# A 64-row matmul of a shared expert's down product is given 128 rows, of which 64 are zeros

## The chip, the cores and the metric

The kernel runs on one core of a Trainium2 chip. The metric is the device time of one execution in microseconds (us); lower is better. The core has a matrix engine (PE in the profile, with its weight loads shown apart as PEld), a vector engine (DVE), a scalar engine (ACT), a general engine (POOL) and a queue engine for transfers (SP).

## What is computed

The reference is one transformer layer in float32 on 2048 tokens of width 512: a cross-attention block, and then a mixture-of-experts network. Only the second matters here:

```python
y_routed = ...                                   # 64 experts, top 6 of each token, at most 384 tokens each
def _shared_swiglu(x, wg, wu, wd):
    return jax.nn.silu(x @ wg.T) * (x @ wu.T) @ wd.T
return y_routed + _shared_swiglu(hidden_states, sh_gate, sh_up, sh_down)
```

The shared expert has 704 hidden columns; `sh_down` maps these 704 back to 512. It is applied to all 2048 tokens.

## The kernel before

**Items.** After the attention phase the program works through 80 *items*. Items 0 to 15 are the shared expert: 8 blocks of 256 tokens, two items for each block, an even one (the first 384 hidden columns, three chunks of 128) and an odd one (the remaining 320: two chunks of 128 and one of 64). Items 16 to 79 are the 64 routed experts (352 hidden columns each: chunks of 128, 128 and 96). The first items and the last two are written out, the others run in a loop. After them a short loop serves the experts that got more than 256 tokens.

**Precision.** Each float32 operand is cut into a high part (`*_hi`, rounded by ACT) and a low part (`*_lo`, the rest, by DVE), and each product is made of three: high times high, high times low, low times high.

**The merged chunk.** The third chunk of an odd shared item has 64 hidden columns, and the code calls it `merged`. Its gate and up columns share one 128-wide product. In the down product, too, two of its three parts share one matmul: `h_hi` stands twice, in rows 0 to 63 and 64 to 127, and `d_lo` holds the low part of the weights in rows 0 to 63 and the *high* part in rows 64 to 127. So high times low and high times high are one matmul over 128 rows. The third part, `h_lo` times `d_hi`, is a matmul over rows 0 to 63 alone.

**Order on PE.** In each item's slot PE does three gate-and-up chunks (`gate_up`, L2481, for the merged chunk L2476), and at the end `down(it - 1)` (L2499), the down product of the item before. A down product has two halves of 128 tokens (`k`); an even shared item has 9 matmuls of 512 columns in each half (18 in all), an odd one 8 (16 in all), the last of each half being the 64-row one. Four transposes of the next tokens (L2458) stand between some chunks: after an odd shared item's down product PE does 48 gate-and-up matmuls before it comes to transposes, after an even one's 24. The engine takes its instructions in the order written, and `down` waits for `h_lo` of all three chunks.

**Order on DVE.** In each slot DVE does `mix` (L2382, silu times up, gives `h`) and `rest` (L2387, gives `h_lo`) for each chunk, and `cut_d` (L2272, L2273) where the item has weights of its own. Side work of the last attention tiles is mixed in at named points; in slots 6 to 11 it makes the rows (`group_weights`) of the table that says which token goes to which expert. POOL scatters those rows to the table (L464), SP loads the table back, and in slot 12 DVE reads it (`read_table`, L2372) before it does that item's `mix`.

The row count of a matmul in the down product is set here:

```python
m = 2 * SH_REST if merged(it, c) and h is B.h_hi else rows_of_chunk(it, c)
```

`SH_REST` is 64, and `rows_of_chunk` gives 64 for the merged chunk and 128 for the other chunks of shared items.

Of the kernel before, what the change touches and what calls it, by code (L numbers as in the profile page):

```python
# [14 lines left out]
F32 = mybir.dt.float32  # L15
# [16 lines left out]
NF = 3  # L32
# [25 lines left out]
SH_REST = P // 2  # L58
# [1867 lines left out]
def merged(it, c):  # L1926

    return it.shared and it.half == 1 and c == NF - 1


def rows_of_chunk(it, c):
    if it.shared:
        return SH_REST if merged(it, c) else P
    return FCH[c][1]
# [80 lines left out]
def item_blocks(nc, B, S, A, ins, table, hbuf, x1d, out):  # L2015
# [63 lines left out]
    def slots_of(it, routed):  # L2079
        return routed[:, bass.ds(it.expert * CB, nb)]  # L2080
# [26 lines left out]
    def chunk(item, c, back):  # L2107

        n = c - back
        return item + n // NF, n % NF  # L2110
# [258 lines left out]
    def vector_program(dve, thirds, side):  # L2369
        def read_table():  # L2370
            dve.wait_ge(S.tab_in, 16)
            dve.tensor_copy(B.ids[:], B.slots[:, :, 0]).then_inc(S.ids_made, 1)  # L2372
            dve.tensor_copy(B.w[:], B.slots[:, :, 1]).then_inc(S.w_made, 1)

        def mix(it, c):
            m = rows_of_chunk(it, c)
            dve.wait_ge(sg_ready.sem, sg_ready.value(it.e, c + 1))
            j, n = chunk(it, c, 2)
            if j.exists:
                dve.wait_ge(h_hi.sem, h_hi.value(j.e, n + 1))  # L2380
            b = (it.half * NF + c) % 2
            dve.tensor_tensor(B.h[0:m, b, 0:W], B.sg[0:m, b, 0:W], gu_banks(it, c)[1], ALU.mult).then_inc(h_ready.sem, 1)  # L2382

        def rest(it, c):
            m = rows_of_chunk(it, c)
            dve.wait_ge(h_hi.sem, h_hi.value(it.e, c + 1))
            dve.tensor_tensor(B.h_lo[0:m, it.half, c, 0:W], B.h[0:m, (it.half * NF + c) % 2, 0:W],  # L2387
                                      B.h_hi[0:m, it.half, c, 0:W].bitcast(F32), ALU.subtract).then_inc(h_lo.sem, 1)

        def shared_results(b):  # L2390

            dve.wait_ge(y_in[b % 2].sem, y_in[b % 2].value(b // 2, 16))
            for k in range(nb):
                dve.wait_ge(y_ready.sem, y_ready.value(b, k + 1))
                dve.tensor_tensor(B.y[:, b % 2, k, :], ps[:, Y0 + k % 2, :], B.y[:, b % 2, k, :],
                                  ALU.add).then_inc(y_taken.sem, 1)

        def slot(it, at):
            if it.known and it.e == SH_ITEMS - 4:
                read_table()  # L2400
            if not it.shared:
                if not it.known or it.e >= SH_ITEMS + 2:
                    dve.wait_ge(y_taken.sem, y_taken.value((it - 2).rows, nb))
                if it.known and it.e == SH_ITEMS:
                    dve.wait_ge(S.w_made, 1)
                dve.tensor_copy(B.wsl[:, it.half, 0:nb], slots_of(it, B.w)).then_inc(w_ready.sem, 1)
            turned = turned_in(it)
            ends = not (it + 1).exists
            at("start")
            cut_gu(dve, it + 1, 0, False)  # L2410
            if ends:
                thirds["dve_gu"](dve, FIRST, 0)
            at("gate")
            mix(it, 0)
            if 0 in turned[0]:
                cut_x(dve, turned[1], 0, False)
                cut_x(dve, turned[1], 1, False)
            rest(it, 0)
            cut_gu(dve, it + 1, 1, False)
            if ends:  # L2420
                thirds["dve_gu"](dve, FIRST, 1)
            mix(it, 1)
            at("middle")
            if 1 in turned[0]:
                cut_x(dve, turned[1], 2, False)
                cut_x(dve, turned[1], 3, False)
            rest(it, 1)
            if ends:
                thirds["dve_x"](dve, FIRST)
            cut_d(dve, it, False)  # L2430
            mix(it, 2)
            rest(it, 2)
            if it.known and it.half == 0 and 1 <= it.turn <= TOKEN_BLOCKS:
                shared_results(it.turn - 1)
            at("end")

        def after(it):
            thirds["dve_gu"](dve, FIRST + 1, 0)
            thirds["mix"](dve, FIRST)
            thirds["dve_gu"](dve, FIRST + 1, 1)  # L2440
            thirds["dve_x"](dve, FIRST + 1)
            thirds["dve_d"](dve, FIRST)

        drive(dve, slot, after, side)

    def transpose_chunk(pe, it, c):
# [14 lines left out]
    def tensor_program(pe, thirds, side):  # L2461
        many = []

        def gate_up(it, c):
            x_p = it.rows_parity
            if c == 0:
                pe.wait_ge(gu_lo.sem, gu_lo.value(it.weights, 2))
                pe.wait_ge(xt_lo.sem, xt_lo.value(it.rows, DC))
            j, n = chunk(it, c, sets)
            if j.exists:  # L2470
                pe.wait_ge(h_ready.sem, h_ready.value(j.e, n + 1))
            steps = [(w, x, d) for w, x in ((B.gu_hi, B.xt_hi), (B.gu_hi, B.xt_lo), (B.gu_lo, B.xt_hi))
                     for d in range(DC)]
            if merged(it, c):
                for i, (w, x, d) in enumerate(steps):
                    last = pe.matmul(ps[:, GU0 + c % sets, 0:W], merged_columns(w, it, d), x[:, x_p, d, 0:W],  # L2476
                                     start=i == 0, stop=i == len(steps) - 1)
            else:
                for half in range(2):
                    for i, (w, x, d) in enumerate(steps):  # L2480
                        last = pe.matmul(gu_banks(it, c)[half], gu_columns(w, it, half, d, c), x[:, x_p, d, 0:W],  # L2481
                                         start=i == 0, stop=i == len(steps) - 1)
            last.then_inc(gu_ready.sem, 1)

        def down(it):
            if not it.exists:
                return
            p = it.half
            begins, ends = not it.shared or it.half == 0, not it.shared or it.half == 1
            pe.wait_ge(d_lo.sem, d_lo.value(it.weights, 1))  # L2490
            pe.wait_ge(h_lo.sem, h_lo.value(it.e, NF))
            for k in range(nb):
                if begins and not (it.known and it.e == 0):
                    pe.wait_ge(y_taken.sem, y_taken.value(it.rows - 1, k + 1))
                steps = [(h, w, c) for h, w in ((B.h_hi, B.d_hi), (B.h_hi, B.d_lo), (B.h_lo, B.d_hi))
                         for c in range(NF) if not (merged(it, c) and h is B.h_hi and w is B.d_hi)]
                for i, (h, w, c) in enumerate(steps):
                    m = 2 * SH_REST if merged(it, c) and h is B.h_hi else rows_of_chunk(it, c)
                    last = pe.matmul(ps[:, Y0 + k % 2, :], h[0:m, p, c, k * P:(k + 1) * P], w[0:m, p, c, :],  # L2499
                                     start=begins and i == 0, stop=ends and i == len(steps) - 1)  # L2500
                if ends:
                    last.then_inc(y_ready.sem, 1)
            if not ends:
                last.then_inc(half_done.sem, 1)

        def slot(it, at):
            turned = turned_in(it)
            gate_up(it, 0)
            at("chunk0")
            if 0 in turned[0]:  # L2510
                transpose_chunk(pe, turned[1], 0)
                transpose_chunk(pe, turned[1], 1)
            gate_up(it, 1)
            at("chunk1")
            if 1 in turned[0]:
                transpose_chunk(pe, turned[1], 2)
                transpose_chunk(pe, turned[1], 3)
            if not (it + 1).exists:
                thirds["rows_turned"](pe, FIRST)
            gate_up(it, 2)  # L2520
            at("chunk2")
            down(it - 1)

        def after(it):
            pe.wait_ge(h_ready.sem, h_ready.value(it.e, 1))
            thirds["gate_up"](pe, FIRST, 0)
            pe.wait_ge(h_ready.sem, h_ready.value(it.e, 2))
            thirds["gate_up"](pe, FIRST, 1)
            thirds["rows_turned"](pe, FIRST + 1)
            many.append(thirds["how_many"](pe))  # L2530
            down(it)
            pe.wait_ge(h_ready.sem, h_ready.value(it.e, NF))

        drive(pe, slot, after, side)
        return many[0]
# [413 lines left out]
```

## Time and profile before

| | us |
|---|---|
| median of 3 runs | 1743.47 |
| lowest and highest of them | 1742.65 and 1744.8 |
| the profiled execution, span from its first to its last instruction | 1742.8 |
| PE busy in it | 1683.7 (97%) |
| DVE busy | 1088.6 (62%) |
| ACT busy | 1030.9 (59%) |
| POOL busy | 771.8 (44%) |

The profiled execution has no time of its own beside its span; the median of the timed runs is 0.7 us above that span. The mean granted clock of PE over it is 0.987 of full speed. The shared items lie between about 625 and 850 us of the span, the routed experts between 850 and 1700.

### The profile page before, as it was taken

What the parts mean: (1) busy time and instruction counts of PE and PEld (TensorE: products, weight loads), DVE (VectorE), ACT (ScalarE), POOL (GpSimd) and SP (SyncE); (2) the same over time, 40 slices, a digit from 0 to 9 for tenths busy, and PEclk for the clock granted to TensorE, in tenths of its full rate; (3) what the DMA queues carried; (4) which work ended last, traced back from release to release, by engine and by line L of the source; (5) the groups of instructions that cost most, each with busy time, mean ns of one, the idle gap of its engine ahead of it and who ended that gap; (6) DMA issues with size and microseconds to landing.
All of it is one profiled execution on the core that took longest, in us unless ns stands there. A gap on an engine that the chain in (4) does not pass through costs nothing.

```text
span 1742.8 us, 35871 instructions
## 1 busy us (share of the span) xinstructions
PE 1683.7 (97%) x11782; PEld 1533.6 (88%) x11782; DVE 1088.6 (62%) x2157; ACT 1030.9 (59%) x1875; POOL 771.8 (44%) x719
## 2 busy tenths in 40 slices
PE   4799999999999999999999999999999999999996
PEld 3588888888888888989999999999999999999995
DVE  7555566777677665343666666666666666666666
ACT  4557766665646452223566666666666666666665
POOL 6513212334323320242255555565555555655555
PEclk9889999999999999999999999999999999999998
DMA  5533433433322532312577777777777777777776
GB/s 199 168 102 94 115 112 94 116 91 108 93 82 80 179 110 87 123 38 89 184 231 227 213 210 231 220 212 211 230 220 211 207 224 227 217 209 222 236 199 184
DMA packets 148634, 287.71 MB, mean 165 GB/s; under 512 B 29230, under 2 KB 66350, under 8 KB 139328
## 3 DMA queue, kind: packets, MB, share of 16 engines
q1 hardware_dynamic: 115584, 236.05, 41.8%
q0 software_dynamic: 32960, 50.51, 13.9%
q8 instruction: 50, 0.82, 0.2%
q14 instruction: 40, 0.33, 0.1%
HBM read 241.83 MB, written 64.52 MB: 176 GB/s over the span
## 4 chain that ended last, share of the span: by engine, by line
PE 88%; issue 3%; ACT 3%; DVE 2%; POOL 1%; DMA 1%; POOLq 1%; DVEq 1%; ACTq 0%; SPq 0%
PE ps L2481 36%; PE ps L2499 19%; PE ps L1470 8%; PE ps L1478 5%; PE ps L1451 4%; PE ps L2458 4%; PE ps L1441 3%; PE ps L1467 2%; PE ps L1493 2%; PE ps L1426 1%; PE ps L2476 1%; PE ps L2822 1%; ACT prob L1138 0%; ACT L1138 0%; ACT L1199 0%
## 5 line engine op out<-in xcount | busy, mean ns | idle before, releaser
L2217 POOL DMA_INDIRECT out<-y,ids_s x128 | 206.5, 1614 | 302.6 <-issue 163.4
L2481 PE MATMUL ps<-xt_hi,gu_hi 128*128 128x256 f32 (+1 forms) x1856 | 303.5, 285 | 0.6 <-issue 0.6
L2481 PE MATMUL ps<-xt_lo,gu_hi 128*128 128x256 f32 (+1 forms) x1856 | 289.9, 278 | 0.0
L2481 PE MATMUL ps<-xt_hi,gu_lo 128*128 128x256 f32 (+1 forms) x1856 | 289.3, 278 | 0.0
L2256 DVE TENSOR_TENSOR gu_lo<-raw_gu,gu_hi 128x1408 fp32r<-128x1408 f32 (+2 forms) x132 | 214.5, 1625 | 112.4 <-ACT gu_hi L2253 108.1
L1138 ACT ACTIVATE prob<-ps 128x512 f32<-128x512 f32 x256 | 152.3, 597 | 185.0 <-PE ps L1451 172.7
L2481 PEld LDWEIGHTS ps<-xt_hi,gu_hi 128*128 128x128 f32 (+1 forms) x1856 | 250.6, 181 | 9.0 <-issue 2.9
L2481 PEld LDWEIGHTS ps<-xt_lo,gu_hi 128*128 128x128 f32 (+1 forms) x1856 | 244.5, 181 | 0.0
L2481 PEld LDWEIGHTS ps<-xt_hi,gu_lo 128*128 128x128 f32 (+1 forms) x1856 | 244.2, 181 | 0.0
L2197 POOL DMA_INDIRECT xg<-h_rows,ids_g x128 | 189.6, 1481 | 115.0 <-POOL ids_g L2192 50.6
L2313 ACT ACTIVATE h_hi<-h 128x256 fp32r<-128x256 f32 (+1 forms) x240 | 100.5, 419 | 223.9 <-DVE h L2382 221.1
L1470 PE MATMUL ps<-v_main,prob 128*128 128x33 f32 x1536 | 208.0, 273 | 0.0
L661 DVE TENSOR_REDUCE nmax<-ps 128x2 fp32r<-128x992 f32 x128 | 152.2, 1189 | 69.5 <-PE ps L1441 59.1
L1470 PEld LDWEIGHTS ps<-v_main,prob 128*128 128x128 f32 x1536 | 193.8, 193 | 0.0
L2304 ACT ACTIVATE sg<-ps 128x256 f32<-128x256 f32 (+1 forms) x240 | 91.1, 379 | 156.8 <-PE ps L2481 106.8
L2253 ACT ACTIVATE gu_hi<-raw_gu 128x1408 fp32r<-128x1408 f32 (+2 forms) x132 | 180.8, 1370 | 0.0
L464 POOL DMA_INDIRECT slot_table<-rows,slot x96 | 95.7, 997 | 135.5 <-DVEq L1095 107.3
L2499 PE MATMUL ps<-d_hi,h_lo 128*128 128x512 f32 (+2 forms) x480 | 140.5, 398 | 0.0
L2382 DVE TENSOR_TENSOR h<-sg,ps 128x256 f32<-128x256 f32 (+1 forms) x240 | 99.2, 413 | 63.2 <-ACT sg L2304 55.4
L2499 PE MATMUL ps<-d_lo,h_hi 128*128 128x512 f32 (+1 forms) x480 | 137.3, 394 | 0.0
L2499 PE MATMUL ps<-d_hi,h_hi 128*128 128x512 f32 (+1 forms) x464 | 134.9, 397 | 0.0
L2387 DVE TENSOR_TENSOR h_lo<-h,h_hi 128x256 fp32r<-128x256 f32 (+1 forms) x240 | 101.0, 421 | 49.4 <-ACT h_hi L2313 47.5
(316 smaller groups left out, 3007.0 us busy)
## 6 DMA issues: line engine op xcount, KB each, us to landing
raw_gu<-in_w_gu SPq DMA_DIRECT2D x70, 1408.0 KB
raw_d<-in_w_d SPq DMA_DIRECT2D x70, 512.0 KB
raw_d<-in_w_d SPq DMA_DIRECT2D x70, 192.0 KB
qs<-qk_rows SPq DMA_DIRECT2D x192, 64.0 KB, 2.2
ks<-qk_rows SPq DMA_DIRECT2D x192, 64.0 KB, 2.1
xa<-in_x SPq DMA_DIRECT2D x16, 256.0 KB, 2.9
qk_rows<-k_hi SPq DMA_DIRECT2D x16, 256.0 KB, 2.2
qk_rows<-k_lo SPq DMA_DIRECT2D x16, 256.0 KB, 2.5
```

Of the source, the lines that this page charges most:

```text
L661: dve.tensor_reduce(nmax[:, n % 2, t, 0], ps[:, SCB:SCB + 2, 0:MAIN], AX, ALU.max, negate=True)
L1138: act.activation(prob[:, n % 2, c, :], ps[:, STB + c % 2, :], ACT.Exp).then_inc(prob_ready.sem, 1)
L1470: last = pe.matmul(ps[:, POB, o:o + HD + 1], prow[:, c, :], v_main[:, b % 2, c, h, :], start=False, stop=c == T - 2)
L2197: pool.indirect_dma_start(out=B.xg[:, p, k, :], out_offset=None, in_=hbuf, in_offset=bass.IndirectOffsetOnAxis(B.ids_g[:, p, k:k + 1], 0), ...
L2217: pool.indirect_dma_start(out=out, out_offset=bass.IndirectOffsetOnAxis(B.ids_s[:, p, k:k + 1], 0), in_=B.y[:, p, k, :], in_offset=None, b ...
L2253: eng.activation(hi, raw, ACT.Copy).then_inc(gu_hi.sem, 1)
L2256: eng.tensor_tensor(lo, raw, hi.bitcast(F32), ALU.subtract).then_inc(gu_lo.sem, 1)
L2313: act.activation(B.h_hi[0:m, it.half, c, 0:W], B.h[0:m, (it.half * NF + c) % 2, 0:W], ACT.Copy).then_inc(h_hi.sem, 1)
L2382: dve.tensor_tensor(B.h[0:m, b, 0:W], B.sg[0:m, b, 0:W], gu_banks(it, c)[1], ALU.mult).then_inc(h_ready.sem, 1)
L2387: dve.tensor_tensor(B.h_lo[0:m, it.half, c, 0:W], B.h[0:m, (it.half * NF + c) % 2, 0:W], B.h_hi[0:m, it.half, c, 0:W].bitcast(F32), ALU.su ...
L2481: last = pe.matmul(gu_banks(it, c)[half], gu_columns(w, it, half, d, c), x[:, x_p, d, 0:W], start=i == 0, stop=i == len(steps) - 1)
L2499: last = pe.matmul(ps[:, Y0 + k % 2, :], h[0:m, p, c, k * P:(k + 1) * P], w[0:m, p, c, :], start=begins and i == 0, stop=ends and i == len ...
```

## The change

The matmul of `h_lo` with `d_hi` in the merged chunk runs over all 128 rows, as the other matmul of that chunk does. For this rows 64 to 127 of `h_lo` and `d_hi` at the merged chunk's place must hold zeros; DVE writes them once, at the end of slot 0. No later instruction of a shared item writes there: `rest` and `cut_d` of the merged chunk write rows 0 to 63.

```diff
+        def clear_merged(it):
+
+            own = slice(SH_REST, 2 * SH_REST)
+            dve.memset(B.h_lo[own, it.half, NF - 1, :].bitcast(F32), 0.0)
+            dve.memset(B.d_hi[own, it.half, NF - 1, :].bitcast(F32), 0.0)
+            dve.drain()
...
             mix(it, 2)
             rest(it, 2)
+            if it.known and it.e == 0:
+                clear_merged(it + 1)
             if it.known and it.half == 0 and 1 <= it.turn <= TOKEN_BLOCKS:
                 shared_results(it.turn - 1)
...
                 for i, (h, w, c) in enumerate(steps):
-                    m = 2 * SH_REST if merged(it, c) and h is B.h_hi else rows_of_chunk(it, c)
+                    m = 2 * SH_REST if merged(it, c) else rows_of_chunk(it, c)
```

On PE, ACT, POOL and SP the same instructions stand in the same order; 16 matmuls and their weight loads (two for each of 8 odd items) have 128 rows in place of 64. On DVE two instructions are new, and they stand at the passage from slot 0 to slot 1. The last rows of item 0 and the first of item 1, with the product `h` (L2382) and the low part `h_lo` (L2387) of each chunk, were:

```order
L2272 TENSOR_TENSOR d_lo<-raw_d,d_hi 128x1024 [waits net_d_hi]
L2273 TENSOR_TENSOR d_lo<-raw_d,d_hi 128x512
L2382 TENSOR_TENSOR h<-sg,ps 128x256 [waits net_h_hi,net_sg_ready]
L2387 TENSOR_TENSOR h_lo<-h,h_hi 128x256 [waits net_h_hi]
L2382 TENSOR_TENSOR h<-sg,ps 128x256 [waits net_h_hi,net_sg_ready]
L2387 TENSOR_TENSOR h_lo<-h,h_hi 128x256 [waits net_h_hi]
```

On DVE at the same place of the changed program stand:

```order
L2272 TENSOR_TENSOR d_lo<-raw_d,d_hi 128x1024 [waits net_d_hi]
L2273 TENSOR_TENSOR d_lo<-raw_d,d_hi 128x512
L2382 TENSOR_TENSOR h<-sg,ps 128x256 [waits net_h_hi,net_sg_ready]
L2387 TENSOR_TENSOR h_lo<-h,h_hi 128x256 [waits net_h_hi]
L2393 MEMSET h_lo 64x256
L2394 MEMSET d_hi 64x512
L2382 TENSOR_TENSOR h<-sg,ps 128x256 [waits net_h_hi,net_sg_ready]
L2387 TENSOR_TENSOR h_lo<-h,h_hi 128x256 [waits net_h_hi]
```

Two memsets have come in ahead of item 1's first `mix`; they wait for no other engine, and nothing else has moved.

## Rows read from the trace of the kernel before

**Rows 1.** The page: PE's busy time, and the chain that ended last.

```profile
PE 1683.7 (97%) x11782; PEld 1533.6 (88%) x11782; DVE 1088.6 (62%) x2157; ACT 1030.9 (59%) x1875; POOL 771.8 (44%) x719
...
PE 88%; issue 3%; ACT 3%; DVE 2%; POOL 1%; DMA 1%; POOLq 1%; DVEq 1%; ACTq 0%; SPq 0%
```

**Rows 2.** Waits of PE: who waited for whom, total us, times, longest.

```profile
PE ps L2481 <- issue: 0.6, 1, 0.6
```

**Rows 3.** Groups on PE and PEld by form, rows*columns: busy us, mean ns | idle before.

```profile
L2499 PE MATMUL ps<-d_hi,h_lo 64*128 64x512 f32 x16 | 8.0, 498 | 0.0
...
L2499 PEld LDWEIGHTS ps<-d_hi,h_lo 128*128 128x128 f32 x336 | 63.8, 190 | 14.4
...
L2499 PEld LDWEIGHTS ps<-d_hi,h_lo 64*128 64x128 f32 x16 | 2.9, 183 | 5.6 <-issue 5.6
```

**Rows 4.** Timeline of PE and PEld in item 7's down product: start, duration, [idle before].

```profile
742.43 0.82 PE L2499 MATMUL ps<-d_hi,h_lo 128*128 128x512 f32 x2
...
742.74 0.18 PEld L2499 LDWEIGHTS ps<-d_hi,h_lo 64*128 64x128 f32 x1 [0.35 <-issue]
...
742.74 0.50 PE L2499 MATMUL ps<-d_hi,h_lo 64*128 64x512 f32 x1
743.17 0.50 PE L2499 MATMUL ps<-d_hi,h_hi 128*128 128x512 f32 x1
743.17 0.19 PEld L2499 LDWEIGHTS ps<-d_hi,h_hi 128*128 128x128 f32 x1 [0.25 <-issue]
```

**Rows 5.** Chain that ended last, 700 to 775 us: start, length, what, instructions.

```profile
703.85 4.09 PE ps L2499 x18
707.94 2.83 PE ps L2481 x24
...
711.21 5.46 PE ps L2481 x48
716.67 4.24 PE ps L2499 x16
720.92 5.66 PE ps L2481 x48
```

**Rows 6.** The same chain, other places.

```profile
691.35 0.20 PE ps L1834 x2
691.55 4.45 PE ps L2499 x16
...
794.54 5.66 PE ps L2481 x48
...
830.64 2.74 PE ps L2481 x24
...
839.95 4.24 PE ps L2499 x16
844.20 2.98 PE ps L2481 x24
...
857.84 2.75 PE ps L2481 x24
```

**Rows 7.** Timeline of DVE, ACT and PE around slots 0 and 1.

```profile
639.96 0.42 DVE L2382 TENSOR_TENSOR h<-sg,ps 128x256 f32<-128x256 f32 x1 [0.82 <-ACT sg L2304]
...
652.03 0.68 DVE L2273 TENSOR_TENSOR d_lo<-raw_d,d_hi 64x512 fp32r<-64x512 f32 x1
...
653.95 0.42 DVE L2387 TENSOR_TENSOR h_lo<-h,h_hi 64x256 fp32r<-64x256 f32 x1 [0.91 <-ACT h_hi L2313]
...
640.80 0.60 ACT L1269 ACTIVATE h2T<-ps 128x512 f32<-128x512 f32 x1
...
644.62 1.00 PE L1801 MATMUL ps<-wg,h2T 128*128 128x64 f32 x8
```

**Rows 8.** Timeline of POOL and DVE around the table, slots 11 and 12.

```profile
779.78 1.17 POOL L464 DMA_INDIRECT slot_table<-rows,slot  x1 [4.91 <-DVEq L1095]
...
791.02 0.26 DVE L2372 CAST ids<-slots 128x192 int32<-128x192 f32 x1 [9.26 <-DMA slots<-slot_table]
...
791.36 0.41 DVE L2382 TENSOR_TENSOR h<-sg,ps 128x256 f32<-128x256 f32 x1
```

## The prediction

> **What bounds the kernel now.** I read the page first: PE is busy for 97% of the span, and 88% of the chain that ended last is PE's own work [rows 1]. The list of waits of PE then says whether it waits in the shared items. It does so once, 0.6 us ahead of a gate-and-up chunk [rows 2]; the other entries of that list lie in the attention phase, in item 0 or in the last loop. So from item 0 to the last expert PE's instructions follow one another, and a microsecond taken out of PE's stream in an odd shared item is one microsecond off the end, as long as nothing else is uncovered by it.
>
> The third view is that of groups by form. The 16 matmuls that the change touches last 498 ns by their records, but ends of matmuls are modelled, so I don't count with durations. What can be counted is the weight load: 16 loads of 64 rows take 183 ns each, less than the 190 ns of those with 128 rows, and yet PEld sat idle for 5.6 us ahead of them, which is 0.35 us for each [rows 3].
>
> The timeline shows what this is. A 128-row matmul starts at 742.43 (the first of the two in its row). The 64-row load behind it does not start until 742.74, 0.31 us later, after 0.35 us of idle time and at the very moment in which its own matmul starts. The next 128-row matmul starts at 743.17, 0.43 us later, and its load at 743.17 too, after 0.25 us of idle time [rows 4]. The common spacing, worked out below, is 0.23 us. So PE does not load ahead from 128 to 64 rows, nor from 64 back to 128, and both passages leave the array without work.
>
> **The sum, part by part.** *The 16 matmuls.* I take spacings from the chain, since there a piece's length runs from one start to the next. An even item's down product, 18 matmuls with 128 rows each, takes 4.09 us, 0.2272 us for one; an odd item's, with 16, takes 4.24 us [rows 5]. With 128 rows throughout the odd one should take 16 x 0.2272 = 3.64 us. That is 0.60 us less, and there are eight: items 1, 5, 7, 9, 11 and 13 show 4.24 as the one in [rows 5], item 15 has 4.24 and item 3 has 4.45 [rows 6]. The 0.2 us more of item 3 I put down to a small matmul of side work just ahead of it (L1834, [rows 6]), which stays. 8 x 0.60 = 4.8 us.
>
> *What follows the product.* The 48 gate-and-up matmuls behind an odd down product take 5.66 us, the 48 behind transposes 5.46 us, and the 24 behind an even down product 2.83 us, which is 5.66 us for 48 [rows 5]. Part of the present 5.66 is the first matmul, whose load came late (the stall's last 0.1 us); without it one would expect 5.46. But a down product of full rows without a stall is followed by the slower spacing in the trace as it is: of the eight even items' products six are followed by 24 in 2.83, one stands ahead of the 0.6 us wait, and only behind the last it is 2.74 [rows 6]. I take the slower spacing: 5.66 stays 5.66, and seven times nothing is won. The other end is 5.46, 7 x 0.20 = 1.4 us more. Behind item 15 stand 24 of an expert, now 2.98 [rows 6]; they become 2.83 or 2.75 (an expert's behind its own down product, [rows 6]), and I take 2.83: 0.15 us.
>
> *The two memsets and the drain on DVE.* The trace has no memset on DVE of more than 6 columns. Above, two-operand instructions of the same sizes bound them: 64 rows x 512 in 0.68 us and 64 x 256 in 0.42 us, together 1.10 us; below, next to nothing [rows 7]. I take 1.10. They stand ahead of item 1's first `h`, for which DVE sat idle 0.82 us [rows 7], so at most 0.28 us comes through. Behind that `h` on ACT is its high part and then a copy of side work at 640.80, done at 641.40, which PE reads at 644.62 [rows 7]. That leaves 3.2 us, so the cost is nothing; without that cover it would be 0.28 us, once.
>
> *What is late next.* Two things could fail to move forward with PE. The first is the wait of 0.6 us [rows 2]: DVE does side work of the routing there ahead of the low part that PE needs. That side work stands behind an `h` that waits, by way of ACT, for PE's own chunk, so it moves with PE; if it did not, 0.60 us of item 1 would be lost there. The second is the table. DVE sat idle for 9.26 us until the table had landed, read it at 791.02, and made item 12's first `h` from 791.36 to 791.77 [rows 8]. PE needs this `h` for the chunk that starts at 794.54 [rows 6]: 2.77 us to spare. Item 11's shorter product takes 0.60 of it. Ahead of that, POOL's last scatters had waited 4.91 us for rows that DVE makes in slot 11 [rows 8], and these follow PE, so that the table comes earlier by what items 1 to 9 have won. 2.2 us stay to spare, and nothing is lost.
>
> **Sum:** 4.8 + 0.15 = 5.0 us. The profiled span of 1742.8 would be 1737.8. The timed runs have their median 0.7 us above that span, and with this 0.7 the forecast is **1738.5 us**, 0.29% less than 1743.47.
>
> **Two rules of the Trainium skill.** The 64-row loads of this trace take 183 ns and the 128-row ones 190 ns [rows 3]. The Trainium skill, "TensorE: Matmul & The Clock Gate", section "LDWEIGHTS (loading the stationary operand)", says that a weight load's time goes by columns, not by rows; by that rule alone the change would be worth nothing, 1743.5 us, against 1738.5 by the chain. The durations agree with it, and the idle time ahead of the loads is what it leaves out. On that the Trainium skill, "TensorEngine Tiling (Array Packing)", section "Key Properties", says that a change of the tiling mode drains the engine; the late loads on both sides of a 64-row matmul [rows 4] agree.
>
> **The rivals.**
>
> *The faster spacing also behind the product (more gain).* As worked out above, 1.4 us more behind seven products and 0.08 us more behind item 15: 6.5 us, 1737.0. For it speaks the last even product (2.74), against it the six with 2.83.
>
> *The table stands still.* If the table's landing did not move with PE, PE would reach slot 13 earlier by 6 x 0.60 = 3.6 us against 2.77 to spare, and would wait for 0.85 us: 1739.4. Against it is that POOL waits for DVE in front of the last scatters.
>
> *The slower spacing outlives the transposes.* The 48 matmuls behind transposes would take 5.66 for 5.46 and the short chunk a little more, some 0.23 us in each of seven blocks: 1.6 us given back, 1740.1. Against it: in [rows 5] the transposes end it.
>
> *The stall belongs to the place, not to the row count.* If the load came late because it is the last of its half, the change would do nothing: 1743.5. Against it: even items end their halves in the same way, and 18 of their matmuls take 4.09 without a gap [rows 5]. The load-time rule named above would end here as well.
>
> *The other side: the slower spacing goes on into the experts.* Today every odd down product breaks it; afterwards nothing but transposes do. If PE carried it through the experts' loop, an expert's first 24 would take 2.83 for 2.75 (0.08) and the 24 behind transposes half of 5.66 - 5.46 more (0.10): 0.18 us x 64 = 11.5 us, that is 1750.0. It cancels the gain from 28 experts on, and makes the kernel slower by over 0.2% from 47 on. Against it: an expert's 24 behind a down product take 2.75 already now [rows 6], and all but the first experts are far from the last shared item.
>
> **How the numbers follow.** Chances: the forecast 0.60; faster spacing 0.18; table 0.09; spacing outlives transposes 0.05; nothing happens 0.05; carried into the experts 0.03. The runs before spread from 1742.65 to 1744.8, so a median is good to some 0.7 us. The range begins at 1737.0 less 0.7 and ends just above 1740.1: **1736.3 to 1740.3** leaves out the last two cases and the tails. 0.2% (3.5 us, 1740.0) is about what a measurement of this kernel can tell from no change. The forecast, the faster spacing and about half of the table's case are below it: faster 0.83, the same 0.14, slower 0.03.
>
> **What the profile afterwards would show.** Right: no group with 64 rows in L2508's place of L2499; no idle PEld in front of those loads; odd down products at 3.64 in the chain, the even ones' spacing; behind them 48 matmuls in 5.66 (or 5.46, if the first rival holds); the distance from one odd product to the next, where no side work stands between, shorter by 0.6 us; item 1's first `h` late by less than 0.3 us and no wait of PE for it. Wrong: an odd product still above 4 us; a new wait of PE in slot 13 for item 12's `h`; an expert's period longer than before.

## The result, and the profile after

The changed kernel takes **1739.27 us** in the median of 9 runs (1737.14 to 1742.44); the kernel before, timed beside it, takes 1744.27 (1742.65 to 1746.42, 9 runs). The ratio is 0.9974 with a 95% interval from 0.9965 to 0.9984: 2.8 to 6.1 us less, 5.0 by the medians. The forecast of 1738.5 us stood on 1743.47 for the kernel before, the median of three runs; with nine it is 1744.27, and this accounts for the 0.8 us between 1738.5 and 1739.27.

The page of the changed kernel, which answers to [rows 1], shows the same bound: first what each engine was busy, then who holds the chain that ended last.

```profile
PE 1675.9 (97%) x11782; PEld 1534.1 (88%) x11782; DVE 1089.4 (63%) x2159; ACT 1030.7 (59%) x1875; POOL 769.1 (44%) x719
...
PE 88%; ACT 3%; issue 3%; DVE 2%; POOL 1%; DMA 1%; POOLq 1%; DVEq 0%; ACTq 0%; SPq 0%
```

The list of PE's waits, which answers to [rows 2] (total us, times, longest); the line numbers have grown, L2490 was L2481 and L2508 was L2499:

```profile
PE ps L2490 <- issue: 0.6, 1, 0.6
```

The one wait inside the shared items is still 0.6 us, so it moved forward with PE. The granted clock of PE from 650 to 845 us is 1.00 of full speed (2.4 GHz) in the traces of both kernels and of every run below, so the clock has no part in the difference.

Groups by form, PE and PEld, which answer to [rows 3]: rows*columns, count | busy us, mean ns | idle before.

```profile
L2508 PE MATMUL ps<-d_hi,h_lo 128*128 128x512 f32 x352 | 107.4, 393 | 0.0
...
L2508 PEld LDWEIGHTS ps<-d_hi,h_lo 128*128 128x128 f32 x352 | 66.8, 190 | 15.0
```

The group with 64 rows is gone, its 16 members have joined the 336, and no idle time ahead of them is charged to the issue any more. The loads themselves became 7 ns *longer* each.

The chain that ended last, of the changed kernel, answers to [rows 5, 6]: start, length in us, what, instructions.

```profile
646.02 4.18 PE ps L2508 x18
...
686.87 3.85 PE ps L2508 x16
...
698.57 4.09 PE ps L2508 x18
702.66 2.83 PE ps L2490 x24
...
705.93 5.46 PE ps L2490 x48
711.39 3.64 PE ps L2508 x16
715.03 5.65 PE ps L2490 x48
...
835.15 2.74 PE ps L2490 x24
...
844.47 4.20 PE ps L2508 x18
...
1662.68 4.20 PE ps L2508 x18
```

Odd products fell from 4.24 to 3.64 us, and item 3's from 4.45 to 3.85, so its extra 0.2 us stayed. The 48 matmuls behind an odd product kept their length.

A warning on reading this trace: its span is 1735.4 us against 1742.8, which is 7.4 us and more than the medians say. From item 0's product at 646.02 to item 16's at 844.47 are 198.45 us, against 203.86 before; the rest of the 7.4 us is an attention phase that was 3.8 us shorter in this execution, less a last loop that was longer. Both vary between executions of one kernel. The stretch from item 0's product to item 16's, the *shared stretch* below, is what can be compared to some tenths of a microsecond, and it will be read from the chain for each experiment. In the kernel before its ends are the first and the last of these pieces:

```profile
649.79 4.18 PE ps L2499 x18
...
685.69 5.66 PE ps L2481 x48
...
853.65 4.20 PE ps L2499 x18
```

The piece between them is an exception that the prediction passed over: these 48 stand behind item 2's transposes and took 5.66 us, where the same 48 take 5.46 in every other run. So 0.2 of the 203.86 us belong to this execution and not to the 64 rows.

DVE's two memsets at the end of slot 0, with what follows them, on the timelines of DVE, ACT and PE:

```profile
635.48 0.27 DVE L2393 MEMSET h_lo<- 64x256 f32 x1
635.80 0.48 DVE L2394 MEMSET d_hi<- 64x512 f32 x1
636.43 0.42 DVE L2382 TENSOR_TENSOR h<-sg,ps 128x256 f32<-128x256 f32 x1
...
635.77 0.39 ACT L2304 ACTIVATE sg<-ps 128x256 f32<-128x256 f32 x1
...
637.21 0.58 ACT L1269 ACTIVATE h2T<-ps 128x512 f32<-128x512 f32 x1
...
640.86 1.00 PE L1801 MATMUL ps<-wg,h2T 128*128 128x64 f32 x8
```

They take 0.75 us together. The `sg` that the next `h` needs is done at 636.16, and `h` starts at 636.43, some 0.25 us later than it could. The copy behind it on ACT ends at 637.79 and PE reads it at 640.86, so this costs nothing.

The table and item 12's `h`, on DVE's timeline, which answer to [rows 8]:

```profile
783.38 0.26 DVE L2372 CAST ids<-slots 128x192 int32<-128x192 f32 x1 [9.36 <-DMA slots<-slot_table]
...
783.72 0.41 DVE L2382 TENSOR_TENSOR h<-sg,ps 128x256 f32<-128x256 f32 x1
```

PE's slot 13, in the chain, which answers to the 794.54 of [rows 6]:

```profile
786.83 5.66 PE ps L2490 x48
```

Item 12's `h` is done at 784.13 and PE needs it at 786.83: 2.70 us to spare. The table moved forward with PE.

### The profile page after: what moved, and what is told of

It is laid out like the page before. It is cut to its first block, busy times and chain, and to the rows that moved or that the text cites. A ratio compares the mean times of both kernels' runs of the same rounds, so it can differ in the third digit from the quotient of the medians.

```text
span 1735.4 us, 35874 instructions
## 1 busy us (share of the span) xinstructions
PE 1675.9 (97%) x11782; PEld 1534.1 (88%) x11782; DVE 1089.4 (63%) x2159; ACT 1030.7 (59%) x1875; POOL 769.1 (44%) x719
## 4 chain that ended last, share of the span: by engine, by line
PE 88%; ACT 3%; issue 3%; DVE 2%; POOL 1%; DMA 1%; POOLq 1%; DVEq 0%; ACTq 0%; SPq 0%
PE ps L2490 37%; PE ps L2508 19%; PE ps L1470 8%; PE ps L1478 5%; PE ps L1451 4%; PE ps L2467 4%; PE ps L1441 3%; PE ps L1467 2%; PE ps L1493 2%; PE ps L1426 1%; PE ps L2485 1%; PE ps L2831 1%; ACT prob L1138 1%; DMA raw_gu<-in_w_gu 1%; ACT L1138 0%
## 5 line engine op out<-in xcount | busy, mean ns | idle before, releaser
L2490 PE MATMUL ps<-xt_hi,gu_hi 128*128 128x256 f32 (+1 forms) x1856 | 303.0, 285 | 0.6 <-issue 0.6
L2490 PE MATMUL ps<-xt_lo,gu_hi 128*128 128x256 f32 (+1 forms) x1856 | 290.3, 278 | 0.0
L2490 PE MATMUL ps<-xt_hi,gu_lo 128*128 128x256 f32 (+1 forms) x1856 | 289.6, 278 | 0.0
L2490 PEld LDWEIGHTS ps<-xt_hi,gu_hi 128*128 128x128 f32 (+1 forms) x1856 | 251.4, 181 | 7.6 <-issue 0.9
L2490 PEld LDWEIGHTS ps<-xt_lo,gu_hi 128*128 128x128 f32 (+1 forms) x1856 | 244.7, 181 | 0.0
L2490 PEld LDWEIGHTS ps<-xt_hi,gu_lo 128*128 128x128 f32 (+1 forms) x1856 | 244.6, 181 | 0.0
L2508 PE MATMUL ps<-d_lo,h_hi 128*128 128x512 f32 (+1 forms) x480 | 137.3, 394 | 0.0
L2508 PE MATMUL ps<-d_hi,h_lo 128*128 128x512 f32 (+1 forms) x480 | 137.3, 394 | 0.0
L2382 DVE TENSOR_TENSOR h<-sg,ps 128x256 f32<-128x256 f32 (+1 forms) x240 | 99.2, 413 | 58.8 <-ACT sg L2304 58.4
L2508 PE MATMUL ps<-d_hi,h_hi 128*128 128x512 f32 (+1 forms) x464 | 134.1, 395 | 0.0
L2387 DVE TENSOR_TENSOR h_lo<-h,h_hi 128x256 fp32r<-128x256 f32 (+1 forms) x240 | 100.9, 421 | 49.4 <-ACT h_hi L2313 49.0
```

## The experiments

The theory: a matmul of 64 rows between matmuls of 128 has its weights loaded late, and so has the one behind it, and this costs time wherever such a matmul stands (0.30 us each by the prediction, 0.40 after the first experiments). The rivals: the place in the order is to blame; a 64-row matmul is slow by itself; the memsets or the moved code make the difference. A second question is the spacing behind the product, on which the prediction had to choose between 5.66 and 5.46 us. All edits are to the changed kernel. The numbers are names (there is no 7). Times in one table, since each group was timed beside the kernel before on the same chip:

| | median us | before beside it | ratio, 95% interval | odd product us | 48 behind it us | shared stretch us |
|---|---|---|---|---|---|---|
| before | | | | 4.24 | 5.66 | 203.86 |
| the change | 1739.27 | 1744.27 | 0.9974 [0.9965, 0.9984] | 3.64 | 5.65 | 198.45 |
| the change once more | 1740.07 | 1745.15 | 0.9972 [0.9961, 0.9984] | 3.64 | 5.66 | 198.53 |
| 1, memsets only | 1745.61 | 1744.69 | 1.0003 [0.9992, 1.0015] | 4.24 | 5.66 | 203.56 |
| 2, 96 rows | 1737.44 | 1744.69 | 0.9953 [0.9940, 0.9966] | 3.67 | 5.46 | 197.39 |
| 3, side by side | 1743.65 | 1744.69 | 0.9988 [0.9979, 0.9997] | 4.07 | 5.66 | 201.86 |
| 4, first half only | 1739.91 | 1744.69 | 0.9972 [0.9961, 0.9982] | 3.84 | 5.66 | 200.35 |
| 5, 96 rows last | 1737.30 | 1745.15 | 0.9963 [0.9949, 0.9977] | 3.65 | 5.47 | 197.28 |
| 6, experts too | 1731.11 | 1745.15 | 0.9928 [0.9912, 0.9943] | 3.64 | 5.66 | 198.44 |
| 8, both | 1732.04 | 1744.95 | 0.9929 [0.9915, 0.9942] | 3.65 | 5.47 | 197.26 |
| 9, in the middle | 1744.45 | 1744.95 | 1.0001 [0.9992, 1.0011] | 4.44 | 5.65 | 204.84 |

The shared stretch is the difference of the starts of two pieces in the chain, item 0's product and item 16's. The odd product is the one that most items show; item 3's is some 0.2 us longer in every run.

**1. The memsets without the rows.**

```diff
-                    m = 2 * SH_REST if merged(it, c) else rows_of_chunk(it, c)
+                    m = 2 * SH_REST if merged(it, c) and h is B.h_hi else rows_of_chunk(it, c)
```

> The two memsets stay, the third part of the merged chunk runs with 64 rows again. Theory (each passage between 128 and 64 rows leaves PE without work): odd items' down products back at 4.24 us in the chain, 16 loads with idle time ahead of them, time as before the change, about 1744.3 us. Rival (the gain comes from what the memsets do to the order of DVE, or from the moved code): 3.64 us cannot come back without 128 rows, but the time would stay near 1739.3.

The chain of this kernel:

```profile
650.01 4.18 PE ps L2508 x18
...
716.60 4.24 PE ps L2508 x16
720.84 5.66 PE ps L2490 x48
...
844.12 2.98 PE ps L2490 x24
...
853.57 4.20 PE ps L2508 x18
```

The products and what follows them are as before the change, and the timed interval (0.9992 to 1.0015) includes 1, so the memsets and the moved code bring nothing that shows and cost nothing that shows. This kernel is also the cleanest reference for the traces, since it differs from the changed one by the rows alone: 203.56 less 198.45 are 5.1 us.

**2. 96 rows in place of 128.**

```diff
-                    m = 2 * SH_REST if merged(it, c) else rows_of_chunk(it, c)
+                    m = rows_of_chunk(it, c) if not merged(it, c) else 2 * SH_REST if h is B.h_hi else 96
```

> The third part of the merged chunk runs with 96 rows, 32 of them zeros, at the same place. If the stall belongs to 64 rows alone, 96 rows behave as in the experts, whose 18 matmuls take 4.20 us: 16 x 0.233 = 3.73 us, and the 48 matmuls behind take 5.46 us as behind an expert's product (24 in 2.75), not 5.66: 1739.3 + 8 x 0.09 - 7 x 0.20 = 1738.6 us. If every row count other than 128 stalls, or if the stall belongs to the place (last of its half), the product is at 4.24 and the time at 1744.3.

```profile
714.48 3.67 PE ps L2508 x16
718.16 5.46 PE ps L2490 x48
```

At the same place in the order 96 rows cost 0.03 us for the two matmuls, against 0.60 in this piece with 64 rows. (3.73 was expected, from the experts' 4.20; but there 6 of 18 matmuls have 96 rows, here 2 of 16.) So it is not the place, and not that the row count differs from 128; it is the 64. And the 48 matmuls behind it took the shorter spacing. The shared stretch is 1.1 us shorter than with 128 rows.

**3. The two 64-row matmuls side by side.**

```diff
+                if it.shared and it.half == 1 and k == 1:
+                    steps = steps[-1:] + steps[:-1]
                 for i, (h, w, c) in enumerate(steps):
-                    m = 2 * SH_REST if merged(it, c) else rows_of_chunk(it, c)
+                    m = 2 * SH_REST if merged(it, c) and h is B.h_hi else rows_of_chunk(it, c)
```

> The third part has 64 rows, but in the second half of the tokens it stands first, so that the two 64-row matmuls of a product stand side by side: two passages between row counts in place of four, as many 64-row matmuls as before. Theory (the passage costs): half the loss comes back, the product at 3.94 us, 1739.3 + 8 x 0.30 = 1741.7 us. Rival (a 64-row matmul is slow by itself): 4.24 us and 1744.3.

```profile
715.97 4.07 PE ps L2510 x16
```

The timeline of PE and PEld around the pair in item 7's product:

```profile
741.54 0.81 PE L2510 MATMUL ps<-d_hi,h_lo 128*128 128x512 f32 x2
741.86 0.18 PEld L2510 LDWEIGHTS ps<-d_hi,h_lo 64*128 64x128 f32 x1 [0.35 <-issue]
741.97 0.19 PEld L2510 LDWEIGHTS ps<-d_hi,h_lo 64*128 64x128 f32 x1
742.20 0.39 PE L2510 MATMUL ps<-d_hi,h_lo 64*128 64x512 f32 x1
742.52 0.19 PEld L2510 LDWEIGHTS ps<-d_hi,h_hi 128*128 128x128 f32 x1 [0.36 <-issue]
```

The first 64-row load is late, the second is not: it starts at 741.97, 0.23 us ahead of its matmul. Then the 128-row load is late, after 0.36 us of idle time. So a load is kept back where the row count changes between 128 and 64, in both directions, and not where it stays at 64. With two changes per product in place of four, the product takes 4.07 us. I had expected 3.94, half of 0.60 saved; the real loss of the kernel before is 0.80 (below), and 4.07 - 3.64 = 0.43 is about half of that. The time of 1743.65 us is nearer to the rival's 1744.3 than to the 1741.7 of the theory, but the timed interval reaches from 0.5 to 3.7 us less than the kernel before, and the 1.7 us by which the shared stretch is shorter than experiment 1's lie inside it.

**4. Half the dose.**

```diff
-                    m = 2 * SH_REST if merged(it, c) else rows_of_chunk(it, c)
+                    m = 2 * SH_REST if merged(it, c) and (h is B.h_hi or k == 0) else rows_of_chunk(it, c)
```

> 128 rows in the first half of the tokens, 64 in the second: half the dose. Theory: the product at about 3.64 + 0.30 = 3.94 us in the chain, the 48 matmuls behind at 5.66 with a late first one, as before; 1741.7 us. If the loss came from one of the two halves alone, 1744.3 or 1739.3.

```profile
715.23 3.84 PE ps L2508 x16
719.07 5.66 PE ps L2490 x48
```

The product takes 3.84 us where I had expected 3.94. So, by the chain, the 64-row matmul of the first half had cost 0.40 us within the product, that of the second only 0.20. The other 0.20 of the second falls into the 48 matmuls behind, whose first one starts late. These 48 take 5.66 us here, with a late first matmul and the shorter spacing, and 5.65 in the changed kernel, without a late one and with the longer spacing: two different reasons for the same number. The timeline behind item 7's product shows both. In this run:

```profile
743.14 0.73 PE L2490 MATMUL ps<-xt_hi,gu_hi 128*128 128x256 f32 x4
743.71 0.62 PE L2490 MATMUL ps<-xt_lo,gu_hi 128*128 128x256 f32 x4
744.16 0.62 PE L2490 MATMUL ps<-xt_hi,gu_lo 128*128 128x256 f32 x4
```

In the changed kernel:

```profile
738.80 0.64 PE L2490 MATMUL ps<-xt_hi,gu_hi 128*128 128x256 f32 x4
739.28 0.64 PE L2490 MATMUL ps<-xt_lo,gu_hi 128*128 128x256 f32 x4
739.75 0.63 PE L2490 MATMUL ps<-xt_hi,gu_lo 128*128 128x256 f32 x4
```

From start to start the first four take 0.57 us in this run and 0.48 in the changed kernel, the next four 0.45 and 0.47. How the 0.40 us divide is less sure than their sum: the chain cuts its pieces where a matmul's record ends, and these ends are modelled. From start to start item 7's product takes 3.93 us in this run (739.21 to 743.14) and 3.64 in the changed kernel (735.16 to 738.80), which puts 0.29 us into the product and 0.11 behind it.

The time cannot tell half the dose from the whole change: 1739.91 us is the rival's 1739.3 rather than the 1741.7 of the theory. But the interval reaches from 3.1 to 6.8 us less than the kernel before, and the shared stretch, 3.2 us shorter than experiment 1's and 1.9 longer than with the change, says that both halves had cost something.

**9. In the middle of its half.** This one puts a number to that.

```diff
+                if it.shared and it.half == 1:
+                    steps = steps[:4] + steps[-1:] + steps[4:-1]
                 for i, (h, w, c) in enumerate(steps):
-                    m = 2 * SH_REST if merged(it, c) else rows_of_chunk(it, c)
+                    m = 2 * SH_REST if merged(it, c) and h is B.h_hi else rows_of_chunk(it, c)
```

> 64 rows as before the change, but the 64-row matmul stands fifth of the eight of its half instead of last. Theory (0.40 us for each 64-row matmul between 128-row ones, wherever it stands): both halves show it in full, the product takes 3.64 + 2 x 0.40 = 4.44 us, more than the 4.24 before, and the 48 behind take 5.66, since the product ends with 128 rows: 7 x 0.2 us more than before the change, about 1746 us. If the stall belongs to the last place, 3.64 us and 1739.3.

```profile
714.89 4.44 PE ps L2510 x16
719.33 5.65 PE ps L2490 x48
```

4.44 and 5.65 us, as the theory says to a hundredth: a 64-row matmul between 128-row ones costs 0.40 us in the middle too, and a product that ends in full rows leaves the longer spacing behind it. The shared stretch grew by 1.3 us against experiment 1; the timed runs cannot tell that from the kernel before (1.0001).

**5. 96 rows in the second half alone.**

```diff
-                    m = 2 * SH_REST if merged(it, c) else rows_of_chunk(it, c)
+                    m = 96 if merged(it, c) and h is B.h_lo and k == 1 else 2 * SH_REST if merged(it, c) else rows_of_chunk(it, c)
```

> 128 rows in the first half of the tokens, 96 in the second, so that one matmul of 96 rows, the last of the product, is left. If a 96-row matmul at the end is what gives the 48 matmuls behind it the shorter spacing (5.46 for 5.66 us), the product takes some 3.65 us, the 48 take 5.46, and the time is 1739.3 - 7 x 0.19 - 0.1 = about 1737.9 us, no worse than with 96 rows in both halves. If both halves are needed for it, 5.66 and 1739.3.

```profile
711.54 3.65 PE ps L2508 x16
715.19 5.47 PE ps L2490 x48
```

One 96-row matmul at the end is enough. The shared stretch is 1.25 us shorter than that of the changed kernel beside it; the timed intervals of the two overlap.

**6. Full rows in the experts.** The third chunk of an expert has 96 rows; here it gets 128 too, with zeros in the rest of `h_hi` and `h_lo`.

```diff
+        def clear_expert(it):
+            own = slice(FCH[2][1], P)
+            dve.wait_ge(h_hi.sem, h_hi.value(it.e, 1))
+            dve.memset(B.h_hi[own, it.half, NF - 1, :].bitcast(F32), 0.0)
+            dve.memset(B.h_lo[own, it.half, NF - 1, :].bitcast(F32), 0.0)
+            dve.drain()
...
             mix(it, 2)
+            if it.known and it.e in (SH_ITEMS, SH_ITEMS + 1):
+                clear_expert(it)
             rest(it, 2)
...
-                    m = 2 * SH_REST if merged(it, c) else rows_of_chunk(it, c)
+                    m = P
```

> The changed kernel, and the experts' third chunk with 128 rows in place of 96 as well; rows 96 to 127 of both parts of h are set to zero once in each of the two buffers. If products of full rows alone always leave the longer spacing behind them, an expert's product falls from 4.20 to 4.09 us and the 24 matmuls behind rise from 2.75 to 2.83: 63 x 0.03 = 1.9 us less, about 1737.4. If the longer spacing belongs to the shared items only, 63 x 0.11 = 6.9 us less, 1732.4.

The chain in the experts, with the first and the last of these products that it holds (items 16 and 77):

```profile
845.19 4.09 PE ps L2517 x18
849.28 2.74 PE ps L2499 x24
...
1656.49 4.11 PE ps L2517 x18
```

An expert's product fell from 4.20 to 4.09 us, and the 24 matmuls behind it did *not* go to 2.83. From 845.19 to 1656.49 are 61 items of 13.30 us each; in the changed kernel 844.47 to 1662.68 are 61 of 13.41. That is 6.9 us less over these 61 items, where 6.9 over 63 was forecast; the medians beside each other lie 9.0 us apart (1731.11 and 1740.07), more than the shorter products explain and no more than the intervals of the two leave open. The kernel is 0.72% faster than the one before, the best that I ran beside number 8. The rule with which I chose in the prediction, that a product of full rows leaves the longer spacing behind, holds behind six of the eight even shared items (not behind item 14's) and fails here.

**8. Numbers 5 and 6 in one.**

```diff
-                    m = P
+                    m = 96 if merged(it, c) and h is B.h_lo and k == 1 else P
```

> The two best versions in one: 128 rows in the experts, and in the merged chunk 128 rows in the first half of the tokens and 96 in the second. If their gains add, the part from item 0's down product to item 16's takes 197.3 us, the experts 832.4 us, and the time is 1.2 us under the 1731.1 of the kernel with 128 rows in both: about 1730 us. If one takes the other's gain away, 1731 or more.

```profile
710.89 3.65 PE ps L2517 x16
714.54 5.47 PE ps L2499 x48
...
843.09 4.09 PE ps L2517 x18
```

In the trace both gains stand side by side. The time of 1732.04 does not show the second one; 1.2 us are less than the spread of its six runs (1728.79 to 1734.96). Number 6 and this one are equal as far as timing can tell.

**The changed kernel once more**, beside numbers 5 and 6:

> The changed kernel once more, to stand beside the next two. 1739.3 us; from the first down product of item 0 to that of item 16 some 198.5 us.

The shared stretch repeats to 0.1 us, the time to 0.8.

## Why the prediction was right

**The bound.** PE's stream through the shared items is the path; what was taken out of it arrived at the end. 5.1 us between the traces of experiment 1 and of the change, 5.0 between the medians, 5.0 forecast. That the medians agree to a tenth is luck, since their interval reaches from 2.8 to 6.1; the 5.1 of the traces is the better witness.

**The 16 matmuls.** Predicted 3.64 us for the odd product, measured 3.64 in seven items, and 3.85 in item 3, which is its 4.45 less the forecast 0.60. Experiments 2, 3, 4 and 9 show that the passage between 64 and 128 rows is what costs the time; that it does so by the late loads is read from the timeline, where idle time charged to the issue stands ahead of the loads at these passages and is gone from the down products once they have none; no run delayed a load by itself.

**What follows the product.** I had taken 5.66 for seven products, and it is 5.65. Here the sum could have gone wrong by 1.4 us. The change removed 0.80 us in each product, not 0.60: 0.40 for each of the two 64-row matmuls (experiment 9; experiment 4 for the first). The 0.60 of the forecast is the part that the chain puts into the product. 0.20 of it came back at once in seven of eight places, since the matmuls behind then ran at the longer spacing. Of some 6.4 us, 1.4 were lost in this way; in the shared stretch experiment 2 regained 1.1 of them and experiment 5 1.2. I had said that this spacing would come and had no reason for it beyond the six even items that showed it, so this part of the success is a pattern carried over, not a cause understood. Behind item 15 I had taken 2.83, and it became 2.74, 0.09 us more of a gain.

**The memsets.** I had bounded them by 1.10 us, and they took 0.75. The `h` behind them came about 0.25 us late, at most 0.28 was forecast, and nothing waited for it. Experiment 1 shows the same from the other side.

**What is late next.** The wait of 0.6 us and the table moved forward with PE. To spare for item 12's `h` were 2.70 us, where I had worked out 2.2; in this execution the table came forward by 7.64 us and PE's slot 13 by 7.71. (For the rival in which the table stands still, 3.6 less 2.77 is 0.83 us and not 0.85; nothing hangs on it.)

**The offset.** I took the median as 0.7 us above the profiled span. That mixed one execution with the median of others: the profiled execution of the changed kernel took 1737.14 us with a span of 1735.4, 1.7 us around it. It made no difference, since only the difference of two times was forecast.

**The rivals.** "Faster spacing" did not come about with 128 rows, but it is what 96 rows give. "The place" and "no effect of the row count" fell with experiments 2 and 9. "The spacing goes on into the experts" did not happen: an expert's item keeps its 13.41 us, and even full rows there do not bring it about. "The slower spacing outlives the transposes" did not happen in the changed kernel, whose 48 behind transposes take 5.46 throughout; the reason given against it, that the transposes end it, had the exception of 685.69 in the very trace it was read from. "The table stands still" is answered above.

**What stays open** is what sets the longer spacing. It stands behind products of full rows in six of eight even items, in all runs here, and the transposes end it, but for the one exception in the trace of before. Item 14's product, item 15's with full rows and those of experiment 6's experts have full rows as well, and behind them it ends after a few matmuls. In these places ACT and DVE are cutting new weights and transfers are landing, and it would be easy to take this for the cause. The trace of the changed kernel speaks against it. Behind item 13's product both go on, and the longer spacing stays to the end:

```profile
810.77 5.65 PE ps L2490 x48
...
814.83 1.36 ACT L2253 ACTIVATE gu_hi<-raw_gu 128x1408 fp32r<-128x1408 f32 x1
```

Here DVE cuts weights from 812.33 to 813.94 too, and the DMA engines are busy for 0.24 of the time. Behind item 4's product, at 702.66, they are busy for 0.53 of it, and behind item 14's, where the spacing ends, for 0.50.

## What to carry to other kernels

Look in the chain for products that take longer than their count of matmuls times the common spacing; then look in the timeline for a weight load with idle time ahead of it, where its neighbours have none. If one matmul has 64 rows among others of 128, padding it with zeros written once is cheap, and here 96 rows served at least as well as 128. A piece that keeps its length across a change may do so for a new reason: undo the change by halves before you conclude that nothing happened in it.

## What I had not expected of the hardware

A matmul of 512 columns and 64 rows between others of 128 cost 0.40 us more than one with 128 rows (4.44 - 3.64 us for two), although its load is the shorter one (183 ns against 190). Two of them side by side cost 0.43 us together, and two with 96 rows 0.03. The Trainium skill, "TensorE: Matmul & The Clock Gate", section "LDWEIGHTS (loading the stationary operand)", counts a load by its columns; here the columns were the same throughout, and what differed was when the load could start.

A matmul of 96 rows as the last of a product, or a stall there, made the 48 behind take 5.46 us plus the stall, where full rows left them at 5.66. Why is open.

Padding the experts' 96 rows to 128 made a product of 18 matmuls 0.11 us shorter, 4.09 for 4.20 us, though it multiplies a quarter of zeros in a third of its matmuls.
